# Row normalisations in pieces of 128 rows, a bias moved from TensorE to VectorE, and earlier turns of the last rows in a graph network

### Which function is being tuned?

```python
def _layernorm(x, axis=-1, eps=1e-05):
    m = jnp.mean(x, axis=axis, keepdims=True)
    v = jnp.var(x, axis=axis, keepdims=True)
    return (x - m) / jnp.sqrt(v + eps)

def _L2_gnn_ref(X, edge_index, edge_values, W, b):
    dst = edge_index[0]
    src = edge_index[1]
    msgs = edge_values[:, None] * X[src]
    AX = jax.ops.segment_sum(msgs, dst, num_segments=X.shape[0])
    return jnp.einsum('nd,od->no', AX, W) + b

def _L3_gnn_ref(x, edge_index, W, W_self):
    messages = jnp.take(x, src, axis=0) @ W
    aggr_out = jax.ops.segment_sum(messages, tgt, num_segments=x.shape[0])
    return aggr_out + x @ W_self
# layer 0: graph convolution with batch normalisation; layer 1: attention over edges
    h = jnp.maximum(_layernorm(x, axis=-1), 0.0)
    x = x + _L0_gnn_ref(h, ...)
    h = jnp.maximum(_layernorm(x, axis=-1), 0.0)
    x = x + _L1_gnn_ref(h, ...)
    h = jnp.maximum(_layernorm(x, axis=-1), 0.0)
    x = x + _L2_gnn_ref(h, edge_index, edge_weight, W, b)
    h = jnp.maximum(_layernorm(x, axis=-1), 0.0)
    x = x + _L3_gnn_ref(h, edge_index, W, W_self)
```

### What was edited?

- Layers 1 to 3 normalise in two pieces of 24 and 25 blocks. VectorE takes mean and variance of each block with `bn_stats` and `bn_aggr`, and works out the inverse deviation and the shift; ScalarE writes each block of `H` with one activation `Relu(scale * X + bias)`. Layer 0 keeps the old form.
- The bias of layer 2 is loaded on all partitions (`b2all`) and added to `X` by VectorE in one pass after that layer's normalisation; the one-row product with `b2row` is gone from `scattered_out`.
- In layer 3 TensorE turns `H` before it waits for the split rows, once VectorE has read `H` for the rest; the turned blocks go to `H`'s own space, and the turns of `ACC` follow alone at the end.

```diff
@@ -153,10 +153,12 @@
         far = sb("far", [P, P], i32)
         dinv = sb("dinv", [P, W])
         lns = sb("lns", [P, 4, W])
+        ln_stats, ln_mv = sb("ln_stats", [P, W, 6]), sb("ln_mv", [P, W, 2])
+        LN_PARTS = [(0, W // 2), (W // 2, W)]
         bns = sb("bns", [P, 8])
         bsum = sb("bsum", [P, (W + 3) // 4])
         cols = sb("cols", [P, 8])
-        b2row = sb("b2row", [1, F])
+        b2all = sb("b2all", [P, F])
         Wm = sb("Wm", [P, 7, P])
         WT = sb("WT", [P, 3, P])
         C = sb("C", [P, FX])
@@ -326,7 +328,7 @@
         hot_sa = r1[:, at:at + P * HB].bitcast(bf16).rearrange("p (u g j q) -> p u g j q", u=2, g=HB // 2, j=P)
         at += P * HB
         assert at <= NR1 and NP == W * F
-        H3T = r1[:, 0:NP]
+        H3T = hflat[:, 0:NP]
         AGT = hflat[:, 0:NP]
         unordered = sb("unordered", [P, 1], i32)
 
@@ -369,6 +371,7 @@
         s_fts = sem("fine_sources_copied")
         s_hinit = sem("first_node_sums_stored")
         s_hsplit = sem("rows_split")
+        s_rest = sem("last_rows_rest_written")
         s_hhi = sem("high_parts_written")
         s_o1 = sem("pair_one_hots_written")
         s_bm = sem("adjacency_built")
@@ -407,6 +410,8 @@
         s_lnc = sem("rows_centred")
         s_lnq = sem("rows_squared")
         s_lnv = sem("row_variances")
+        s_lnr = sem("inverse_deviations_and_shifts_of_rows")
+        s_lnd = sem("rows_normalised")
         s_lns = sem("row_deviations")
         s_h = sem("h_ready")
         s_tab = sem("gather_table_stored")
@@ -895,6 +900,25 @@
                 v.wait_ge(s_lns, l + 1)
                 step(v.reciprocal(inv, dev))
                 step(v.scalar_tensor_tensor(H, H, 0.0, inv.unsqueeze(2).broadcast_to([P, W, F]), ALU.max, ALU.mult))
+
+
+            def layer_norm_by_windows(l):
+
+                mean, var, dev, inv = (lns[:, k, :] for k in range(4))
+                for c, (first, end) in enumerate(LN_PARTS):
+                    for w in range(first, end):
+                        ins = v.bn_stats(ln_stats[:, w, :], X[:, w, :])
+                    step(ins)
+                    for w in range(first, end):
+                        ins = v.bn_aggr(ln_mv[:, w, :], ln_stats[:, w, :])
+                    step(ins)
+                    step(ts(var[:, first:end], ln_mv[:, first:end, 1], LN_EPS, None, ALU.add))
+                    v.sem_inc(s_lnv, 1)
+                    v.wait_ge(s_lns, 2 * l + c)
+                    step(v.reciprocal(inv[:, first:end], dev[:, first:end]))
+                    step(v.scalar_tensor_tensor(mean[:, first:end], ln_mv[:, first:end, 0], -1.0, inv[:, first:end], ALU.mult, ALU.mult))
+                    v.sem_inc(s_lnr, 1)
+                v.wait_ge(s_lnd, 2 * l)
 
 
             v.wait_ge(s_lin, 32)
@@ -1199,7 +1223,7 @@
                 v.wait_ge(s_eaw[u], 16 * len(range(u, PB, 2)))
             v.wait_ge(s_axw, 16 * GR * PB)
 
-            layer_norm(1)
+            layer_norm_by_windows(1)
             v.sem_inc(s_h, 1)
             v.wait_ge(s_tdst, 32)
             v.wait_ge(s_vs, COLS_READY)
@@ -1331,10 +1355,11 @@
 
 
 
-            layer_norm(2)
+            layer_norm_by_windows(2)
             v.sem_inc(s_h, 1)
 
             step(v.tensor_copy(ramp2, iota[:, :].unsqueeze(2).broadcast_to([P, P, 2])))
+            step(tt(X[:, :, :], X[:, :, :], b2all[:, :].unsqueeze(1).broadcast_to([P, W, F]), ALU.add))
 
             def add_sources(n):
 
@@ -1363,10 +1388,11 @@
 
             add_blocks(2)
 
-            layer_norm(3)
+            layer_norm_by_windows(3)
             v.sem_inc(s_h, 1)
             v.wait_ge(s_hhi, 2)
             step(tt(h_rem, H, H3[:, :, 0, :], ALU.subtract))
+            v.sem_inc(s_rest, 1)
             step(v.tensor_copy(H3[:, :, 1, :], h_rem))
             step(tt(H3[:, :, 2, :], h_rem, H3[:, :, 1, :], ALU.subtract))
             v.sem_inc(s_hsplit, 1)
@@ -1663,12 +1689,13 @@
             def scattered_out(bank, w, n):
                 for j in range(n):
                     o = bank4(bank)[:, j, :]
-                    mm(o, HT[:, (w + j) * P:(w + j + 1) * P], WT[:, 2, :], stop=False)
-                    ins = mm(o, ones[0:1, :], b2row[:, :], start=False)
+                    ins = mm(o, HT[:, (w + j) * P:(w + j + 1) * P], WT[:, 2, :])
                 return ins
 
             products(2, scattered_out)
 
+            t.wait_ge(s_rest, 1)
+            transposes(4, lambda w: H[:, w, :])
             t.wait_ge(s_hsplit, 2)
             for b in range(NBK + 1):
                 if b < NBK:
@@ -1681,8 +1708,7 @@
                 if b < NBK:
                     aggregate(1, b, adj3[b % 3], range(28, W))
             t.wait_ge(s_z, NB + 1)
-            transposes(4, lambda w: ACC[:, w, 0:F])
-            transposes(5, lambda w: H[:, w, :])
+            transposes(5, lambda w: ACC[:, w, 0:F])
             t.wait_ge(s_trc, 6 * NB)
 
             def plain_out(bank, w, n):
@@ -1710,7 +1736,7 @@
                 act.dma_start(o, m.rearrange("(p a) -> p a", a=1)).then_inc(s_w, 16)
             act.dma_start(C[:, F + 1:FX], we).then_inc(s_w, 16)
             act.dma_start(VX[:, 1:X1], we).then_inc(s_w, 16)
-            act.dma_start(b2row[:, :], b2.rearrange("(a n) -> a n", a=1)).then_inc(s_w, 16)
+            act.dma_start(b2all[:, :], b2.rearrange("(a n) -> a n", a=1).broadcast_to([P, F])).then_inc(s_w, 16)
             act.wait_ge(s_w, WEIGHTS)
             act.wait_ge(s_wt, 1)
             activation(C[:, :], psum[:, 4, 0:FX], ACT.Copy, scale=-SCALE)
@@ -1733,6 +1759,15 @@
                 activation(HT[:, 0:NP], hflat[:, 0:NP], ACT.Square).then_inc(s_lnq, 1)
                 act.wait_ge(s_lnv, l + 1)
                 activation(lns[:, 2, :], lns[:, 1, :], ACT.Sqrt).then_inc(s_lns, 1)
+
+            def layer_norm_by_windows(l):
+                for c, (first, end) in enumerate(LN_PARTS):
+                    act.wait_ge(s_lnv, 2 * l + c)
+                    activation(lns[:, 2, first:end], lns[:, 1, first:end], ACT.Sqrt).then_inc(s_lns, 1)
+                    act.wait_ge(s_lnr, 2 * l + c - 1)
+                    for w in range(first, end):
+                        ins = activation(H[:, w, :], X[:, w, :], ACT.Relu, bias=lns[:, 0, w:w + 1], scale=lns[:, 3, w:w + 1])
+                    ins.then_inc(s_lnd, 1)
 
             layer_norm(0)
             for g in range((FB + 3) // 4):
@@ -1877,20 +1912,20 @@
             sum_products(1, HT, ACT.Relu, cols[:, 4:5])
             batch_norm(1, ACT.Identity, AGT)
 
-            layer_norm(2)
+            layer_norm_by_windows(2)
             act.wait_ge(s_h, 3)
             act.wait_ge(s_tab, 48)
 
             for m in range(PRE_N, ALL_N):
                 copy_weighted(m)
 
-            layer_norm(3)
+            layer_norm_by_windows(3)
             act.wait_ge(s_h, 4)
             activation(H3[:, :, 0, :], H, ACT.Copy).then_inc(s_hhi, 1)
+            copy_blocks(4, H3T)
             for b in range(NBK):
                 copy_nodes(1, b)
-            copy_blocks(4, HT)
-            copy_blocks(5, H3T)
+            copy_blocks(5, HT)
 
 
 # ---- launch: one core; inputs and outputs as the reference has them ----

```

### What does the profiler show before the change?

How to read it: one execution, slowest core, us unless ns; L and a number is a source line. 1 busy time by engine, 2 the same in 40 slices (tenths; PEclk the granted TensorE clock), 3 DMA queues, 4 the chain that set the end, 5 groups by cost and what they waited for, 6 DMA issues and landing times.

```text
span 5552.8 us, 102659 instructions
## 1 busy us (share of the span) xinstructions
PE 4793.4 (86%) x38297; PEld 3481.8 (63%) x38297; DVE 3804.4 (69%) x6119; ACT 2157.5 (39%) x3962; POOL 2084.3 (38%) x2152
## 2 busy tenths in 40 slices
PE   1299999957998898888889889859999999699997
PEld 0276666726777777777777777625555554456665
DVE  4888888847777777777777777649999987410001
ACT  0166666634555555555555555522222210000001
POOL 4122210006777777777777777400000000001110
PEclk6599999978999999999999999979999999599998
DMA  7156665527888888888888788728888887156664
GB/s 218 61 180 212 212 205 198 171 99 189 221 212 216 217 216 211 216 218 218 214 212 214 207 214 218 208 100 291 302 290 298 298 295 306 57 172 206 205 205 119
DMA packets 1235747, 1154.86 MB, mean 208 GB/s; under 512 B 466831, under 2 KB 1148676, under 8 KB 1205876
## 3 DMA queue, kind: packets, MB, share of 16 engines
q1 hardware_dynamic: 779992, 802.55, 45.1%
q10 hardware_dynamic: 367775, 193.76, 12.3%
q0 software_dynamic: 87488, 151.98, 11.7%
HBM read 691.89 MB, written 468.81 MB: 209 GB/s over the span
## 4 chain that ended last, share of the span: by engine, by line
PE 48%; SPq 29%; DVE 10%; issue 5%; DMA 4%; POOL 3%; ACT 1%; DVEq 0%; POOLq 0%; ACTq 0%
PE psum L1383 46%; SPq L624 6%; SPq L627 5%; SPq L621 5%; SPq L505 4%; DVE R L856 4%; SPq L632 3%; DMA H<-local_dst_pairs 3%; SPq L483 2%; SPq L613 2%; DVE H L856 2%; DVE ACC L856 1%; SPq L606 1%; POOL R L784 1%; POOL G L833 1%
## 5 line engine op out<-in xcount | busy, mean ns | idle before, releaser
L1383 PE MATMUL psum<-R,HT 128*128 128x384 bf16 x6076 | 1084.6, 326 | 59.8 <-DVEq L1372 59.8
L1701 ACT ACTIVATE HT<-psum 98x512 f32<-98x512 f32 (+2 forms) x1527 | 979.8, 680 | 382.0 <-PE psum L1383 308.3
L1383 PE MATMUL psum<-R 128*128 128x98 bf16 (+3 forms) x6858 | 981.0, 281 | 70.3 <-DVE R L856 27.8
L1701 ACT ACTIVATE H<-psum 128x512 f32<-128x512 f32 (+1 forms) x752 | 448.9, 597 | 1494.6 <-PE psum L1605 797.5
L833 POOL DMA_INDIRECT G<-gather_table,cols_pc x908 | 866.9, 955 | 422.0 <-issue 271.9
L833 POOL DMA_INDIRECT H<-gather_table,cols_pc x896 | 856.7, 956 | 286.2 <-issue 265.9
L1383 PEld LDWEIGHTS psum<-R,HT 128*128 128x128 bf16 x6076 | 566.9, 97 | 383.6 <-DVEq L1372 60.1
L1383 PE MATMUL psum<-R,ACC 128*98 128x128 bf16 x10752 | 787.7, 222 | 0.0
L1383 PEld LDWEIGHTS psum<-R,ACC 128*98 128x98 bf16 x10752 | 750.8, 127 | 0.3
L1383 PEld LDWEIGHTS psum<-R 128*128 128x128 bf16 (+1 forms) x6858 | 568.0, 111 | 226.2 <-issue 36.9
L856 DVE TENSOR_TENSOR R<-ACC,G 128x2048 bf16<-128x2048 bf16 x592 | 620.6, 1097 | 118.1 <-PE psum L1383 113.3
(11 more groups left out here) (237 smaller groups left out, 5964.2 us busy)
## 6 DMA issues: line engine op xcount, KB each, us to landing
weighted_blocks<-HT ACTq DMA_DIRECT2D x224, 784.0 KB
adjacency_blocks<-HT SPq DMA_DIRECT2D x74, 1568.0 KB, 5.7
ACC<-weighted_blocks SPq DMA_DIRECT2D x37, 3136.0 KB, 11.3
R<-weighted_blocks SPq DMA_DIRECT2D x37, 3136.0 KB, 10.8
HT<-adjacency_blocks SPq DMA_DIRECT2D x50, 1568.0 KB, 6.6
H<-local_dst_pairs SPq DMA_DIRECT2D x113, 512.0 KB
weighted_blocks<-H SPq DMA_DIRECT2D x72, 784.0 KB
R<-attr_parts SPq DMA_DIRECT2D x451, 99.0 KB
```

The lines of the kernel that those rows point to most:

```text
L1383: return nc.tensor.matmul(o, lhs_t, rhs, start=start, stop=stop)
L1701: return nc.scalar.activation(o, a, f, **kw)
```

### How fast was the old version?

| | |
|---|---|
| median of 3 executions | 5549.42 us (5527.61 to 5551.05) |
| profiled execution, its own time | 5554.38 us |
| span in its profile | 5552.8 us |
| TensorE busy, matmuls | 4793.4 us (86%) |
| VectorE busy | 3804.4 us (69%) |
| ScalarE busy | 2157.5 us (39%) |
| GpSimd busy | 2084.3 us (38%) |
| mean granted TensorE clock | 0.935 |
| chain that ended last, by engine | PE 48%, SP's queue 29%, DVE 10% |

### Faster or slower?

The edit saved 1.7% of the run time.

| | before | after |
|---|---|---|
| median | 5549.42 us (5527.61 to 5551.05, 3 runs) | 5451.30 us (5445.22 to 5451.39, 3 runs) |
| ratio to before | | 0.9831, 95% interval 0.9806 to 0.9857 |
| span of the profiled execution | 5552.8 us | 5449.7 us |
| mean granted TensorE clock | 0.935 | 0.950 |

The account below looks back on a forecast made before the run. The prediction followed the chain of waits, with layer 2's last products, slowed by one-row bias products, as the largest gain. 58 + 31 + 9 - 2 = 96 us off gave 5453 us, stated as 5456, range 5430 to 5487.

Parts of the forecast that it names:

- one small product: Layer 2's last products: dropping the one-row bias products takes 58 us off, 34.5 at the least if the clock stays 0.50.
- three normalisations win 10 us each, 31 in all: Layers 1 to 3: normalising in pieces ends near 23.5 us instead of 33.7, saving about 10 us, 31 for three.
- My strongest other way: Small operations at 0.5 to 0.6 us, normalisations 50 us each, clock still 0.50: 5557 us, no gain; no separate chance given.
- the early turns of `H` win 9 us: Layer 3's end: of 19 us of turns, those of H move under the splitting of the rows, 9 us off.
- VectorE's added pass of 6.7 us costs about 2 us: Layer 2's bias on VectorE adds a 6.70 us pass while TensorE waits for the table's store; about 2 us come back.
- The sum: Whole kernel: 58 + 31 + 9 - 2 = 96 us saved, giving 5453 us; 5456 was stated.

### Why was the prediction right?

The change makes the kernel 1.7% faster (ratio 0.9831, interval 0.9806 to 0.9857; 5549.42 to 5451.30 us), and the main cause is one small product. Layer 2's last products took 69.13 us because a product of a single row, which added the bias, stood between full ones; without it they take 11.76 us, and the bias alone brought 53 us (41 to 64) when nothing else was changed.

- **Forecast: three normalisations win 10 us each, 31 in all.** This term was mis-sized: 33.7 us became 27.5, so 6.2 each and 18.5 in all, and the kernel with the new normalisations alone was 18.6 us faster. The step that failed is the price of one of ScalarE's activations on 128 x 128 elements, taken as 0.27 to 0.30 us from a plain copy of that size. Bias and scale come from columns of SBUF here, and each adds 0.093 us: 0.389 us from one to the next with both, 0.296 with one, 0.204 with none. (So the copy's 0.27 us, the duration of a single one, was more than a plain activation costs in a row, and less than one with two columns.) The 49 activations took 19.1 us in the place of 13 to 15, which is where the missing 4 us of each normalisation are. My strongest other way, 0.5 to 0.6 us for each small operation and no gain, did not come about: VectorE's statistics took 0.20 us each in a row. VectorE's side was sized well: statistics of 24 blocks took 4.75 us and their aggregation 1.70, for which I had 4.8 and 2.
- **Forecast: the early turns of `H` win 9 us.** Right: 19.2 us between the landing of the sums and the last products became 10.5. TensorE had nothing else to do while the rows were split.
- **Forecast: VectorE's added pass of 6.7 us costs about 2 us.** It cost about 0.5 us: the end of the normalisation to the next product went from 12.5 to 12.9 us, and is 12.3 us in the kernel with the bias as a product over full rows, which lacks the pass. The pass itself ends before the store of the table does, 3680.83 against 3682.57 us.
- **The sum.** Forecast 96 us, measured 98 by the medians and 94 by the ratio. The stretches that the change touches sum to 83.5 us; in a second timing the whole kernel gained 87 us (75 to 99). Between 83.5 and 98 lies above all the attention stage, which the change does not touch: it took 2431.4 us in the first profile of the kernel after, 2447.6 in the second, and 2431 to 2467 over the profiles of this study, with and without each part of the change. In the first comparison it happened to be 17.8 us shorter. So the 12 us that the normalisations fell short were covered by luck, and the forecast total was nearer than its terms deserved. The luck lay with the whole timing and not with one execution: its three executions took 5445 to 5451 us, the four of the second 5462 to 5470. What makes that stage's length differ was not found.

### What carries over to other kernels?

Add a bias where a full-width pass has time to spare, or write it as a product over all 128 rows; a product of one row among full f32 products cost 57 us for 49 blocks, and full of zeros but for one row it cost 10. Before cutting a normalisation into one activation for each 128 columns, count 0.39 us for each with bias and scale from columns, against 0.27 for two passes on VectorE, and divide the blocks between the engines: that took a normalisation from 27.5 to 20.6 us (with all three so, the whole kernel was 11 us faster, within overlapping intervals). Compare long kernels stretch by stretch and time the same kernel twice: a stage that nothing touches moved by 16 us between two profiles of one kernel, and two executions of one kernel lay 39 us apart.

### What did the runs show of the hardware that I had not expected?

- A product over 64 rows between products over 128 loses the overlap of the weight loads (0.42 us from one f32 product to the next instead of 0.22) and keeps the clock at 1.00; one row loses both. Numbers of rows between 1 and 64 were not tried. The loads themselves last as long, 0.30 us against 0.29. The Trainium skill (TensorE: Matmul & The Clock Gate, LDWEIGHTS (loading the stationary operand)) says that fewer rows do not shorten a weight load; the trace agrees, and the cost lies in what the load can hide under.
- The clock fell from 1.00 to 0.50 with TensorE's busy share at 1.00, about 2.5, 3.3 and 5 us after the first one-row product in the three profiled kernels that have it, so the busy row is no guide to the clock.
- VectorE's added pass slowed GpSimd, but not directly. In the kernel after, the two gathers that GpSimd issues took 1480 ns each; in the same kernel with the bias as a product over full rows, and so without the pass, 941. The pass is over 2.5 us before the first gather begins. But it puts VectorE's next passes, in bf16 and each over two operands in SBUF, back by 6.7 us, so that they run beside the gathers; without the added pass they are over 3.1 us before. The first kernel, then the second (start, duration, engine, line, operation):

```profile
3674.14 6.69 DVE L861 TENSOR_TENSOR X<-X,b2all 128x6272 f32<-128x6272 f32 x1
3683.01 2.75 DVE L861 TENSOR_TENSOR R<-l,cols_pc 128x1568 bf16<-128x1568 bf16 x3
3683.31 1.49 POOL L846 DMA_INDIRECT l<-gather_table,nidx  x1 [149.50 <-DMA gather_table<-H]
```

```profile
3695.75 1.22 DVE L861 TENSOR_TENSOR G<-cols_pc,G 128x2048 bf16<-128x2048 bf16 x1
3700.11 0.94 POOL L846 DMA_INDIRECT l<-gather_table,nidx  x1 [153.18 <-DMA gather_table<-H]
```

  The same split holds in the other profiles looked at: 1470 to 1492 ns with the pass, 941 to 946 without. The Trainium skill (SBUF — State Buffer, SBUF: two separate sides) says that VectorE with two SBUF inputs and a GpSimd operation that reads SBUF exclude each other on a shared pair of ports. That would make the gathers wait for VectorE's bf16 passes; the times fit, but no run here tests it by itself. TensorE's first product waits for the first of them, which landed 3.05 us after it began, against 2.46 without the pass: that is the half microsecond that the pass did cost.
